# Edge-end logits taken from widened value projections in a four-layer graph network

## The diff under test

In layer 0 the projection of the node features gets two more columns, which hold the two ends of each edge; it is done in two halves, since four graphs of 130 columns don't fit a bank. VectorE copies the two columns out, GpSimd splits them into three bf16 parts in four steps, TensorE transposes them, ScalarE copies the rows out, VectorE spreads one operand over the graphs, and one bf16 product forms the logits beside the mask. In layer 3 the value projection holds, for each head, two end columns, 32 features and a column of ones; the fourth graph's values go to the group's own bank. The same split, transposition and spread follow, with one operand spread instead of two. The mask of layer 2 (called the third layer in the change) as an f32 operand is no longer kept for itself: VectorE forms it from the bf16 mask, in the buffer of the last layer's values. The first halves of the norms `ne` and `nf` move from VectorE to ScalarE, as two pieces each. All due times are set anew, and the set-up steps are merged into the order one by one. The diff is cut to its core.

```diff
+ACT_NORMS = ("ne", "nf",)
...
+        e_col0 = tiles(SHARED, "e_col0", [P, ENDS, PER_GROUP])
+        e_left0 = tiles(SHARED, "e_left0", [P, ENDS, PER_GROUP])
+        e_left3 = tiles(SHARED, "e_left3", [P, ENDS, PER_GROUP, HEADS])
+        e_parts0 = tiles(SHARED, "e_parts0", [P, ENDS * (P + PARTS0)], BF16)
+        e_parts3 = tiles(SHARED, "e_parts3", [P, ENDS * (P + PARTS3)], BF16)
+        e_rows0 = tiles(SHARED, "e_rows0", [P, ENDS, P], BF16)
+        e_rows3 = tiles(SHARED, "e_rows3", [P, ENDS, P], BF16)
+        e_rhs0 = tiles(SHARED, "e_rhs0", wide, BF16)
+        e_rhs3 = tiles(SHARED, "e_rhs3", wide, BF16)
...
+        def slots(tile, part, heads):
+
+            ends = tile[:].rearrange("p (d w) -> p d w", d=ENDS)[:, :, 0:P].rearrange("p d (g s) -> p d g s", g=PER_GROUP)
+            return ends[:, :, :, part * heads:part * heads + heads]
+
+        def side(tile, end):
+
+            return tile[:, end * P:(end + 1) * P]
+
+        def ones_of(tile, end, parts):
+            at = 0 if end else parts
+            return side(tile, end).rearrange("p (g s) -> p g s", g=PER_GROUP)[:, :, at:at + parts]
+
+        def of_graph(g):
+
+            return slice(g * SLOT, (g + 1) * SLOT)
+
+        def ends3(c):
+
+            return h3[c][:, :, :, 0:ENDS].rearrange("p g h d -> p d g h")
+
+        def bias_of(k):
+            return bias_f[:, k * P:(k + 1) * P]
+
+        bias_f3 = bias_f[:, BIASES * P:BIAS_W].rearrange("p (h k) -> p h k", h=HEADS)
+
+        def ones_in_h3(c):
+
+            return h3[c][:].rearrange("p g h k -> p g (h k)")[:, :, 0:P]
...
+            def split(u, layer, after, logits, left, parts, heads):
+
+                yield layer + "_p0"
+                for producer, count in after:
+                    pool.wait_ge(S[producer], count)
+                first_part = own_step(g_.tensor_copy(slots(parts, 0, heads), logits))
+                yield layer + "_left"
+                pool.wait_ge(S["pool_own"], first_part)
+                rest = own_step(g_.tensor_tensor(left, logits, slots(parts, 0, heads), ALU.subtract))
+                yield layer + "_p1"
+                pool.wait_ge(S["pool_own"], rest)
+                second_part = own_step(g_.tensor_copy(slots(parts, 1, heads), left))
+                yield layer + "_p2"
+                pool.wait_ge(S["pool_own"], second_part)
+                g_.tensor_tensor(slots(parts, 2, heads), left, slots(parts, 1, heads), ALU.subtract).then_inc(S[layer + "_split"], 1)
...
+                yield from split(u, "l0", [("l0_ends", u.nth(2, 1))] + free, e_col0[e][:].unsqueeze(3), e_left0[e][:].unsqueeze(3), e_parts0[e], 1)
...
+                yield from split(u, "l3", [("l3_h", u.done)] + free, ends3(c), e_left3[e][:], e_parts3[e], HEADS)
...
-                v.tensor_scalar(zero_m[l][:], adj[l][:], 0.0, -1.0, ALU.is_equal, ALU.mult)
-                v.tensor_scalar(one_m[c][:], adj[l][:], 1.0, None, ALU.is_equal).then_inc(S["masks"], 1)
-
+                v.tensor_scalar(zero_m[l][:], adj[l][:], 0.0, -1.0, ALU.is_equal, ALU.mult).then_inc(S["masks"], 1)
+
+                for half in range(2):
+                    yield "l0_ends", half
+                    dve.wait_ge(S["l0_val"], u.nth(2, half))
+                    if not half and u.k >= SHARED:
+                        dve.wait_ge(S["l0_split"], before(u.k, SHARED))
+                    v.tensor_copy(e_col0[e][:, :, HALF * half:HALF * half + HALF],
+                                  u.own[:, 0:HALF * VAL0].rearrange("p (g k) -> p g k", g=HALF)[:, :, P:VAL0].rearrange("p g d -> p d g")
+                                  ).then_inc(S["l0_ends"], 1)
+                yield "l0_rhs"
+                if u.k >= SHARED:
+                    dve.wait_ge(S["l0_z"], before(u.k, SHARED))
+                step(u, "l0_rhs", ["l0_row"], lambda: v.tensor_tensor(
+                    e_rhs0[e][:], e_rows0[e][:, 0, :].unsqueeze(1).broadcast_to(wide), graph_sel[:], ALU.mult))
...
+                yield "l2_one"
+                dve.wait_ge(S["one_mask"], u.done)
+                if u.k >= CHAINS:
+                    dve.wait_ge(S["h_out"], PER_GROUP * before(u.k, CHAINS))
+                v.tensor_scalar(ones_in_h3(c), one_m1[c][:], 1.0, None, ALU.add).then_inc(S["l2_one"], 1)
...
-                step(u, "l3_rhs", ["l3_b2"], lambda: v.tensor_tensor(
-                    e_rhs[e][0:64, :, :], e_part[e][0:64, 2, :].unsqueeze(1).broadcast_to([64, HEADS, P]), head_sel[0:64, :, :], ALU.mult))
-                yield "l3_lhs"
-                step(u, "l3_lhs", ["l3_b2"], lambda: v.tensor_tensor(
-                    e_lhs[e][64:P, :, :], e_part[e][64:P, 2, :].unsqueeze(1).broadcast_to([64, PER_GROUP, P]), graph_sel[64:P, :, :], ALU.mult))
+                if u.k >= SHARED:
+                    dve.wait_ge(S["h_z"], PER_GROUP * before(u.k, SHARED))
+                step(u, "l3_rhs", ["l3_row"], lambda: v.tensor_tensor(
+                    e_rhs3[e][:], e_rows3[e][:, 0, :].unsqueeze(1).broadcast_to([P, HEADS, P]), head_sel[:], ALU.mult))
...
+            def norm_half(u, norm, dst, src):
+                if norm not in ACT_NORMS:
+                    return
+                yield norm + "_x"
+                act.wait_ge(S[norm + "_rstd"], u.done)
+                for g in range(HALF):
+                    last = nc.scalar.activation(dst[:, g, :], src[:, g, :], ACT.Copy, scale=rstd[u.c][:, g:g + 1])
+                last.then_inc(S[norm + "_x"], 1)
...
-                yield "l0_val"
-                move(u, "l0_val", "l0_valp", val[c][:], own, ACT.Identity, bias=1.0)
+                for half in range(2):
+                    yield "l0_val", half
+                    act.wait_ge(S["l0_valp"], u.nth(2, half))
+                    nc.scalar.activation(val[c][:, HALF * half:HALF * half + HALF, :],
+                                         u.own[:, 0:HALF * VAL0].rearrange("p (g k) -> p g k", g=HALF)[:, :, 0:P],
+                                         ACT.Identity, bias=1.0).then_inc(S["l0_val"], 1)
+                yield "l0_row"
+                if u.k >= SHARED:
+                    act.wait_ge(S["l0_z"], before(u.k, SHARED))
+                move(u, "l0_row", "l0_eT", e_rows0[e][:].rearrange("p d k -> p (d k)"), u.own[:, 0:ENDS * P])
...
-                yield "l3_b0"
+                yield "l3_h"
+                act.wait_ge(S["l3_hp"], u.done)
+                three = PER_GROUP - 1
+                nc.scalar.activation(h3[c][:, 0:three, :, :], u.odd[:, 0:three * VAL3].rearrange("p (g h k) -> p g h k", g=three, h=HEADS),
+                                     ACT.Copy)
+                nc.scalar.activation(h3[c][:, three, :, :], u.own[:, 0:VAL3].rearrange("p (h k) -> p h k", h=HEADS),
+                                     ACT.Copy).then_inc(S["l3_h"], 1)
+                yield "l3_row"
                 if u.k >= SHARED:
                     act.wait_ge(S["h_z"], PER_GROUP * before(u.k, SHARED))
-                if u.k == 0:
-                    act.wait_ge(S["prep_step"], prepared["kz"])
-                for part, after in enumerate(("l3_ep", "l3_d1", "l3_d2")):
-                    if part:
-                        yield f"l3_b{part}"
-                    move(u, f"l3_b{part}", after, e_part[e][:, part, :], u.own[:, 0:P], ACT.Identity, bias=kz3[:, 0:1])
-                yield "l3_h"
-                move(u, "l3_h", "l3_hp", h3[c][:, :, :, 0:HEAD_C],
-                     u.odd[:, :].rearrange("p (g h k) -> p g h k", g=PER_GROUP, h=HEADS))
+                move(u, "l3_row", "l3_eT", e_rows3[e][:].rearrange("p d k -> p (d k)"), u.own[:, 0:ENDS * P])
...
-                yield "l0_valp"
-                pe.wait_ge(xT_loaded[l], u.loaded)
-                if k >= CHAINS:
-                    pe.wait_ge(S["h_out"], PER_GROUP * before(k, CHAINS))
-                for g in range(PER_GROUP):
-                    last = t.matmul(cut(own, g), x0T[l][:, g, :], first_w("W0"), start=True, stop=True)
-                last.then_inc(S["l0_valp"], 1)
+                for half in range(2):
+                    yield "l0_valp", half
+                    if half:
+                        pe.wait_ge(S["l0_ends"], u.nth(2, 0))
+                    else:
+                        pe.wait_ge(xT_loaded[l], u.loaded)
+                        if k == 0:
+                            pe.wait_ge(S["prep_act"], 2)
+                        if k >= CHAINS:
+                            pe.wait_ge(S["h_out"], PER_GROUP * before(k, CHAINS))
+                    for g in range(HALF):
+                        last = t.matmul(own[:, g * VAL0:(g + 1) * VAL0], x0T[l][:, HALF * half + g, :], first[:, 0, :], start=True, stop=True)
+                    last.then_inc(S["l0_valp"], 1)
+                yield "l0_eT"
+                if k == 0:
+                    pe.wait_ge(S["prep_step"], prepared["gat"])
+                pe.wait_ge(S["l0_split"], u.done)
+                for end in range(ENDS):
```

(167 more changed lines are left out.)

273 lines of the change are left out of this document (147 added, 126 removed), and 193 rows, old and new, of the table AT.

## What the kernel has to compute

```python
def _L0_gnn_ref(h, adj, W, a):
    Wh = jnp.einsum('bni,io->bno', h, W)
    e1 = Wh @ a[:OUT_F, 0]
    e2 = Wh @ a[OUT_F:, 0]
    e = e1[:, :, None] + e2[:, None, :]
    e = jnp.where(e > 0, e, ALPHA * e)
    scores = jnp.where(adj > 0, e, neg)
    attention = jax.nn.softmax(scores, axis=2)
    return jax.nn.elu(jnp.einsum('bnm,bmo->bno', attention, Wh))
...
def _L3_gnn_ref(node_feats, adj_matrix, W, b, a):
    h = (node_feats @ W.T + b).reshape(Bb, Nn, Hh, Cc)
    l_src = jnp.einsum('bihc,hc->bih', h, a_src)
    l_dst = jnp.einsum('bjhc,hc->bjh', h, a_dst)
    logits = jax.nn.leaky_relu(l_src[:, :, None, :] + l_dst[:, None, :, :], ALPHA)
    logits = jnp.where(adj_matrix[..., None] == 1, logits, NEG_INF)
    probs = jax.nn.softmax(logits, axis=2)
    return jnp.einsum('bijh,bjhc->bihc', probs, h).reshape(Bb, Nn, Hh * Cc)
x = _layernorm(x + _L0_gnn_ref(x, adj, ...))
x = _layernorm(x + _L1_gnn_ref(x, adj, ...))
x = _layernorm(x + _L2_gnn_ref(x, nodemask, adj, ...))
x = _layernorm(x + _L3_gnn_ref(x, adj, ...))
```

## The kernel as it stood

| | |
|---|---|
| median of 3 runs | 499.01 us (497.2 to 499.94) |
| profiled execution, its time and its span | 497.07 us, 495.3 us |
| busy TensorE, VectorE, ScalarE, GpSimd | 436.3, 410.4, 369.4, 302.2 us |
| mean granted TensorE clock | 0.968 of full speed |

### Its profile

One profiled execution on the slowest core, in us unless ns is written; L12 is line 12 of the kernel. 1 busy time (PEld: TensorE's weight loads), 2 busy tenths in 40 slices (PEclk: granted clock), 3 DMA queues, 4 the chain that ended last, 5 costly groups with the idle time before them and its releaser, 6 DMA issues.

```text
span 495.3 us, 9484 instructions
## 1 busy us (share of the span) xinstructions
PE 436.3 (88%) x3215; PEld 378.3 (76%) x3255; DVE 410.4 (83%) x996; ACT 369.4 (75%) x1070; POOL 302.2 (61%) x411
## 2 busy tenths in 40 slices
PE   5997778999998899989989999979998789997763
PEld 3975667889887787877978878868788779876543
DVE  3989999898999878789988799888786898877642
ACT  1786967668897699895787869888897667688550
POOL 0037589965766944559785564567776986642122
PEclk9999999999999999999999999999999999899855
DMA  8746500000012200101111010000000000000000
GB/s 319 238 134 203 175 24 23 1 4 0 23 44 87 86 23 3 53 12 47 44 44 44 2 44 1 23 24 1 23 1 23 1 3 2 23 2 23 21 23 21
DMA packets 12446, 23.41 MB, mean 47 GB/s; under 512 B 1504, under 2 KB 1760, under 8 KB 12384
## 3 DMA queue, kind: packets, MB, share of 16 engines
q1 hardware_dynamic: 11664, 21.24, 13.1%
q10 hardware_dynamic: 720, 1.39, 0.7%
HBM read 18.43 MB, written 4.19 MB: 46 GB/s over the span
## 4 chain that ended last, share of the span: by engine, by line
DVE 28%; POOL 26%; PE 20%; ACT 16%; issue 5%; DMA 2%; another core or an unknown queue 1%; ACTq 0%; SPq 0%; DVEq 0%; POOLq 0%
POOL rstd L817 12%; DVE stats L624 4%; DVE h_nmax L771 4%; PE own_bank L1069 3%; ACT qT L1009 3%; POOL sc L801 3%; DVE val L768 2%; ACT pr L912 2%; POOL t L851 2%; ACT pr L1009 2%; DVE sc L768 2%; PE odd_bank L1236 2%; PE own_bank L1080 2%; POOL veps L813 2%; PE own_bank L1236 2%
## 5 line engine op out<-in xcount | busy, mean ns | idle before, releaser
L817 POOL TENSOR_TENSOR rstd<-veps,half_pow 128x4 f32<-128x4 f32 x112 | 118.3, 1057 | 6.3
L906 ACT ACTIVATE xT<-own_bank 128x512 f32<-128x512 f32 x80 | 47.6, 605 | 21.3 <-PE own_bank L1069 20.8
L813 POOL TENSOR_SCALAR veps<-stats 128x4 f32<-128x4 f32 x80 | 22.1, 277 | 62.2 <-DVE stats L624 62.0
L851 POOL TENSOR_TENSOR t<-t,res 128x512 f32<-128x512 f32 x16 | 20.6, 1285 | 46.7 <-DVE t L777 46.7
L801 POOL TENSOR_TENSOR sc<-sc,x 128x512 f32<-128x512 f32 x16 | 20.9, 1309 | 42.3 <-DVE sc L696 42.3
L1009 ACT ACTIVATE pr<-sc,h_nmax 128x128 f32<-128x128 f32 x128 | 41.2, 405 | 7.1 <-DVE h_nmax L771 6.9
L1009 ACT ACTIVATE qT<-val,h_nmax 128x128 f32<-128x128 f32 x128 | 41.0, 403 | 1.5 <-DVE h_nmax L771 1.1
L624 DVE BATCH_NORM_STATS2 stats<-t 128x6 f32<-128x256 f32 x96 | 36.1, 418 | 7.0 <-POOL t L851 6.8
L624 DVE BATCH_NORM_STATS2 stats<-sc 128x6 f32<-128x256 f32 x96 | 36.1, 419 | 3.8 <-POOL sc L801 3.7
L1236 PE MATMUL odd_bank<-h,xT 128*128 128x33 f32 x256 | 35.2, 283 | 0.4 <-ACT xT L1013 0.4
L1080 PEld LDWEIGHTS own_bank<-w,xT 128*128 128x128 f32 x256 | 33.6, 192 | 1.8
(11 more groups left out here) (189 smaller groups left out, 1383.6 us busy)
## 6 DMA issues: line engine op xcount, KB each, us to landing
x0T<-xT_in SPq DMA_DIRECT2D x16, 256.0 KB, 3.6
adj<-adj_in SPq DMA_DIRECT2D x16, 256.0 KB, 3.1
x<-x_in SPq DMA_DIRECT2D x16, 256.0 KB, 2.8
scan<-adj_in SPq DMA_DIRECT2D x16, 256.0 KB, 2.9
out<-res SPq DMA_DIRECT2D x16, 256.0 KB, 2.0
work<-weights_in ACTq DMA_DIRECT2D x1, 768.0 KB, 5.7
bias_f<-biases_in ACTq DMA_DIRECT2D x1, 320.0 KB, 7.6
first<-first_in SPq DMA_DIRECT2D x1, 256.0 KB, 3.3
```

Source lines behind the costliest of these rows:

```text
L813: ins = g_.tensor_scalar(veps[c][:], m2_of(c), eps, None, ALU.add)
L817: g_.tensor_tensor(rstd[c][:], veps[c][:], half_pow[:], ALU.pow).then_inc(S[norm + "_rstd"], 1)
L851: g_.tensor_tensor(t1[c][:], t1[c][:], res[c][:], ALU.add).then_inc(S["l3_res"], 1)
L906: nc.scalar.activation(dst, src, func, **kw).then_inc(S[name], 1)
```

## Expected

The prediction took TensorE to bound the kernel: 59.8 us removed, at most 14, 7 and some 3 added, net about -36 us. With a third of the saving expected to survive, it forecast 486 us, range 470 to 503.

## Timing with the edit

The kernel now needs 2.7% more time.

The changed kernel takes 512.48 us (median of 4 runs, 509.27 to 515.36), against 499.48 us before: a ratio of 1.0266 with a 95% interval of 1.0184 to 1.0348. It is slower by 13 us. One run further on, of 515.4 us, counts as being in a slower state that executions can fall into, and is left out of the median and ratio of its kernel. In the profiled execution the span went from 495.3 to 512.8 us and the mean granted TensorE clock from 0.968 to 0.927.

The account below looks back on a forecast made before the run.

Parts of the forecast that it names:

- the first one: Middle of the run: TensorE, busy 65.23 of 70 us, bounds the kernel, so a cut there should reach the end.
- The rival named in the forecast: Two chains plus GpSimd queueing: each group holds its bank some 5 us longer, costing 13 us: 512 us; chance of slower 0.28.
- -36 us for TensorE: TensorE's products: 59.8 us of f32 products and bf16 corrections go, new bf16 products and wider projections come; net about -36 us.
- +24 for ScalarE: ScalarE: drops 17.8 us of copies, takes 64 norm pieces (24) and row and split copies (about 18); +24 us.
- -18 for VectorE: VectorE: sheds two norm halves, one of 10.7 us and one alike, other swaps about cancel; -18 us by estimate.
- +35 for GpSimd: GpSimd: gains 128 tiny steps at 0.277 us, +35 us, spread over waits that it has.
- the transposes: TensorE: 64 added bf16 products of 128 columns, at 0.223 us each, at most 14 us.
- wider projections: TensorE: the wider value projections add some 3 us.

## Looking back

### Why the prediction was wrong

**The step that failed was the first one: that TensorE bounds this kernel because it is busy for 65 of 70 us, so that a cut there reaches the end.** It took busy time for the bound. In the kernel before, with only these products thinned (f32 products made bf16 products of the same shape on constants, which leaves the edge ends out of the logits; steps, waits and order untouched), the products fell from 52.7 to 19.2 us, yet the time did not fall by the 33 us that were freed; it rose from 498.0 to 504.7 us. From 150 to 350 us, where the clock stood at 1.00 in both, TensorE was busy 5 us less in every 100 and no group was done earlier. Each engine has a fixed order and waits step by step on the others; the freed time turned into idle time of TensorE. The profile before had hinted at it in another place, the chain that ended last, followed back from the last instruction to what released each step:

```profile
## 4 chain that ended last, share of the span: by engine, by line
DVE 28%; POOL 26%; PE 20%; ACT 16%; issue 5%; DMA 2%; another core or an unknown queue 1%; ACTq 0%; SPq 0%; DVEq 0%; POOLq 0%
```

TensorE holds 20% of that chain, less than VectorE and GpSimd. It is a hint only: with the very same products, TensorE held 29% of it when just two norm halves were moved to ScalarE, and 33% when the kernel before was merged in another order. The Trainium skill, Perfetto Trace Analysis, section Identifying the Most-Contended Engine, says that the busy share of matmuls is no good measure of how close TensorE is to its limit. The trace agrees: from 200 to 270 us TensorE was busy 65.23 us with 505 weight loads before and 64.57 us with 440 after.

**The main cause of the outcome is that the cut bought nothing (498.0 to 504.7 us with the thinned products alone), while the changed kernel lost 13 us. The one part of this loss for which a run speaks is a TensorE that idles more and then runs at half clock: with the clock brought back, 3 to 5 of the 13 us were gone.** TensorE was idle for 70.7 us of the span, at most 59.0 before. By the mean clock of the whole span (0.968 of 495.3 us before, 0.927 of 512.8 us after), time at the lower of the two levels, 1.2 GHz where the upper is 2.4, grew from 2 x 0.032 x 495.3 = 32 to 2 x 0.073 x 512.8 = 75 us; ahead of the last stretch at half clock, with which both traces end, from 7 to 44 us. Half rate for 43 us more can cost 21 us at most (an estimate, if everything waited for TensorE). The same form of product, attention values by transposed weights, before and after:

```profile
L1087 PE MATMUL own_bank<-val,pT 128*128 128x128 f32 x256 | 33.8, 276 | 0.2
```

```profile
L1221 PE MATMUL own_bank<-val,pT 128*128 128x128 f32 x256 | 36.8, 291 | 3.3 <-ACT pT L1010 3.3
```

It went from 276 to 291 ns on the mean. What TensorE did before the clock fell is shown at 342.5 us: it had been busy 6.75 of 8.5 us, and then ran 10.3 us at half rate with the other engines waiting. One run speaks for the clock as a cause and not only a sign; that added work can hardly help in another way is an argument, not a measurement. With some 21 us of spare dense products in TensorE's waits, the changed kernel's clock stood at 1.00 from 150 to 450 us (0.95, 0.93 and 0.96 without them), and it took 507.1 us in place of 512.5 (2.0% above the kernel before, measured beside it, in place of 2.7%). The gain is probable, not certain: the intervals of the two overlap. With the removed f32 work put back as spare work, the mean clock was 0.965, and the time 531.5 us: what the clock gives back doesn't pay for 50 us of work that stands on the chain. The Trainium skill, TensorE: Matmul & The Clock Gate, Part 1, says that the throttled clock is the default state and that activity releases it. The trace agrees: the kernel with less for TensorE to do is the one with the low clock, 0.927 after 0.968, and spare work raised it to 0.959.

**A further part was lost before the clock dipped, in the first 150 us.** Until there the changed kernel had run only 3.4 us at half clock. All engines, before and after, over these 150 us (busy time and instructions of TensorE, its weight loads, VectorE, ScalarE and GpSimd, then the clock and what the DMAs moved), and the stores of the 16 groups, first to last:

```profile
0.00:150.00 150.00, 130.13 (x942) 111.48 (x954) 132.35 (x333) 108.13 (x324) 90.16 (x127) 1.00 0.30 100
```

```profile
0.00:150.00 150.00, 119.09 (x847) 100.06 (x848) 120.87 (x316) 108.11 (x336) 94.23 (x158) 0.99 0.30 97
```

```profile
L493 SPq DMA_DIRECT2D out<-res x16: 332/343/348, 130.0 to 492.7; - x16
```

```profile
L548 SPq DMA_DIRECT2D out<-res x16: 332/338/348, 142.2 to 510.2; - x16
```

The first group was stored 12 us later. Of its weight loads the changed kernel had done 848 of 3031 (28.0%) where the kernel before had done 954 of 3255 (29.3%); at the 6.4 loads per us that it did from 150 to 450 us it was some 6 us behind (an estimate). With the spare products, which brought the clock back, the first store still came at 143.3 us.

**The rival named in the forecast, slower by 13 us, had the right time, and its mechanism stands in part.** It was that each group holds its bank some 5 us longer through the two new chains and GpSimd's queue. In the traces a group held its bank, from the first weight load of its projection to its store, 164.5 us before and 173.1 us after (means of 16); between that first load and the mask product of layer 0's logits it took 6.5 us before and 10.2 us after (medians). So the banks were held longer. GpSimd's finer steps are not the reason: with six of the eight new ones per group left out the kernel took 510.0 us, not clearly less than 512.5, and a group held its bank 173.7 us (in a run of 515.4 us). How far the longer hold is itself a result of the clock is not shown: with the spare products it was 169.2 us. Another order was no cure: both kernels merged anew by one rule took 505.7 us before and 533.3 us after the change.

**The sums of the terms were nearly right, some terms were not.** The forecast was -36 us for TensorE, +24 for ScalarE, -18 for VectorE and +35 for GpSimd. By the groups, 59.8 us left TensorE and about 29 us came (6.6 for the new logits, 9.2 for the transposes, 3.9, 5.5 and 3.4 more for the wider projections and their bias), -31 us. The wider projections had been put at 3 us and took 12.8; the transposes at 14 and took 9.2. The other engines' busy time moved by +20, -20 and +23 us. Yet none of these sums was a share of the time. Moving the norm halves to ScalarE shows it best: the same move cost 7 us in the old order (506.2 us against 498.8) and is worth 11 us in the new one (523.4 us without it, 512.5 with it).

**What stays open.** With the clock restored from 150 to 450 us the changed kernel is still 9 us behind the kernel before (507.1 against 498.0 us beside it). What makes the first 150 us longer no run took apart. TensorE's order at their start, before and after, from the projection of the first group to the mask product that ends its logits:

```profile
5.93 2.08 PE L1129 MATMUL own_bank<-first,x0T 128*128 128x128 f32 x8 [0.63 <-DMA x0T<-xT_in]
...
12.33 0.63 PE L1140 MATMUL own_bank<-pos_m,big_gat 128*128 128x512 bf16 x1
```

```profile
8.06 1.23 PE L1269 MATMUL own_bank<-first,x0T 128*128 128x130 f32 x4 [4.02 <-DMA x0T<-xT_in]
...
16.53 0.38 PE L1282 MATMUL own_bank<-pos_m,big_gat 128*128 128x512 bf16 x1
```

The first logits are done at 16.9 in place of 13.0 us: the node features arrive later, and the two halves, the split and the spread stand one behind the other with little else ready. Further on, the projection of the sixth group starts at 49 us in place of 26. How much of these 3.9 us and of that later start reaches the end is not shown, nor whether the chain or the order of the steps is to blame.

### What to carry to other kernels

A busy share near 94% on one engine is not a bound where every engine has a fixed order and the chain that ended last passes through all of them; before counting freed time as gain, thin the engine's work alone in one run; its share of that chain is a hint, and moved from 20 to 33% here with the work unchanged. Where TensorE's work is cut and its time becomes waits, read the granted clock by windows of the body: in this kernel the cut was worth nothing, the time at half clock more than doubled, and cheap dense products put into the waits brought the clock up again. Compare the first store and the work done early in the run as well: a loss that is there before the clock dips has another cause. A part of a change that is moved between engines has no price of its own; the same two norm halves cost 7 us in one order and saved 11 in another.

### What the runs showed of the hardware that was not expected

Work added to TensorE made the kernel no slower and probably faster: 96 bf16 products of 512 columns took the mean granted clock from 0.927 to 0.959 and the time from 512.5 to 507.1 us. Runs of the very same kernel differ with their clock as well. Of 21 runs of the kernel before, the six at a mean clock of 0.972 to 0.977 took 495.5 to 497.8 us, and the nine at 0.958 to 0.962 took 499.3 to 502.0. Which of the two follows the other these runs don't tell, and the clock isn't all of it: the changed kernel took 509.3 us at 0.943, but 510.4 at 0.929 and 514.6 and 515.4 at 0.927.
